# Moving a batch's second-row arithmetic on VectorE, and the loop-count loads on TensorE and ScalarE, in a cross-attention and mixture-of-experts kernel

### What does this kernel compute?

```python
# attention, B=8, F=512 tokens, T=77 keys, D=512
h = jnp.tanh(txt_proj[:, None, :, :] + feat_proj[:, :, None, :] + b)
rho = jnp.einsum('bftd,d->bft', h, w[:, 0])
rho = rho + (1.0 - qm)[:, None, :] * NEG
att = jax.nn.softmax(rho, axis=-1)
txt_h = jnp.einsum('bft,btd->bfd', att, textual_features)
w_s = jnp.tanh(jnp.einsum('bfd,od->bfo', txt_h, Wcw) + bcw)
b_s = jnp.tanh(jnp.einsum('bfd,od->bfo', txt_h, Wcb) + bcb)
x = x + (w_s * features + b_s)              # features = layernorm(x) before
# experts, E=8, top 1, on h = layernorm(x)
idx = jnp.argmax(softmax(h @ gate_w.T + gate_b), axis=-1)
hdn = relu(einsum('ecd,edf->ecf', buf, w1) + b1)
out = (einsum('ecf,efd->ecd', hdn, w2) + b2)[idx, pos] * top_prob * keep
```

### Which lines change?

On VectorE, `second_rows(bb - 1)` of the iterations 1 to 5 moves ahead of the copies of the projected features, of the router rows and of the parts of x; in iteration 6 it stays where it was. On ScalarE and TensorE the two register loads that give a loop's group count and first group are taken out of the loop's function: those of the next batch are done right behind the loop of this one.

```diff
@@ ScalarE
-            def keys(bb):
+            def key_groups(bb):
                 n = act.value_load(ctl[0:1, 0, bb:bb + 1], min_val=1, max_val=NG)
                 k0 = act.value_load(ctl[0:1, 1, bb:bb + 1], min_val=0, max_val=B * NG)
+                return n, k0
+
+            def keys(bb, n, k0):
                 act.wait_ge(s_ffree, DC * (bb + 1))
                 with act.Fori(0, n) as g:
...
+            n, k0 = key_groups(0)
             for bb in range(B):
-                keys(bb)
+                keys(bb, n, k0)
+                if bb + 1 < B:
+                    n, k0 = key_groups(bb + 1)
                 if 1 <= bb < B - 1:
                     score_exp(bb - 1)
@@ VectorE
                 if bb == B - 1:
                     read_counts(B - 2)
+                if 1 <= bb < B - 2:
+                    second_rows(ep, bb - 1)
                 if bb + 2 < B:
                     for c in range(DC):
                         evac_f(bb + 2, c)
...
                 if bb >= B - 2:
                     attend(ep, bb)
-                if 1 <= bb < B - 1:
+                if bb == B - 2:
                     second_rows(ep, bb - 1)
@@ TensorE
-            def scores(bb):
+            def key_groups(bb):
                 n = pe.value_load(ctl[0:1, 0, bb:bb + 1], min_val=1, max_val=NG)
                 k0 = pe.value_load(ctl[0:1, 1, bb:bb + 1], min_val=0, max_val=B * NG)
+                return n, k0
+
+            def scores(bb, n, k0):
                 if bb > 0:
                     pe.wait_ge(s_zs, bb)
                 with pe.Fori(0, n) as g:
...
+            n, k0 = key_groups(0)
             for bb in range(B):
-                scores(bb)
+                scores(bb, n, k0)
+                if bb + 1 < B:
+                    n, k0 = key_groups(bb + 1)
                 if 2 <= bb < B - 1:
                     expert_counts(bb - 2)
```

### What did one profiled run look like?

The page is one execution under the profiler, slowest core; times in us unless marked ns, Lnnn a source line. Parts: engine busy times, 40 slices in busy tenths (PEclk is TensorE's granted clock), DMA queues, the critical chain, the costliest instruction groups (busy, mean ns, idle before and its releaser), DMA issues.

```text
span 1243.8 us, 20236 instructions
## 1 busy us (share of the span) xinstructions
PE 1098.3 (88%) x5953; PEld 872.4 (70%) x5954; DVE 680.0 (55%) x1400; ACT 572.7 (46%) x915; POOL 111.6 (9%) x222
## 2 busy tenths in 40 slices
PE   5888889898884714999999999999999999999995
PEld 5666355455451203888888999888999999988994
DVE  6935161554238053657656545767545644577864
ACT  1254978774876902433343333444333233344441
POOL 0000000122023061000100000100100100010101
PEclk9999999898897756999999999999999999999998
DMA  9730000101003042433423422534422522253430
GB/s 315 294 114 1 0 24 12 69 35 68 34 34 128 8 164 86 154 101 106 148 97 110 137 67 69 193 105 125 147 67 67 175 87 67 67 190 114 148 119 22
DMA packets 79500, 126.50 MB, mean 102 GB/s; under 512 B 7754, under 2 KB 40650, under 8 KB 79462
## 3 DMA queue, kind: packets, MB, share of 16 engines
q1 hardware_dynamic: 68422, 99.92, 24.2%
q0 software_dynamic: 8336, 26.01, 5.7%
q10 hardware_dynamic: 2704, 0.10, 0.2%
HBM read 91.62 MB, written 37.90 MB: 104 GB/s over the span
## 4 chain that ended last, share of the span: by engine, by line
PE 54%; issue 3%; DVE 2%; DMA 2%; ACT 0%; POOL 0%; DVEq 0%; ACTq 0%; POOLq 0%; SPq 0%
PE PS L1305 28%; PE PS L1354 25%; DMA xin<-dispatched 1%; PE PS L1293 1%; DVE hh L1000 1%; DVE y_out L1043 0%; DVE xl L1020 0%; ACT relu_out L616 0%; POOL out_dram L476 0%; DVE y_out L1030 0%; DMA dispatched<-x_all,slot_idx 0%; DVE w2l L991 0%; PE PS L1320 0%; DVE hx L1014 0%; POOL dispatched L465 0%
## 5 line engine op out<-in xcount | busy, mean ns | idle before, releaser
L616 ACT ACTIVATE relu_out<-PS,b1T 128x512 f32<-128x512 f32 (+1 forms) x256 | 137.7, 581 | 431.3 <-PE PS L1305 363.5
L555 ACT ACTIVATE h_ring<-featT,txtT 128x512 f32<-128x512 f32 x400 | 246.8, 708 | 45.4 <-PE PS L1234 39.7
L1305 PE MATMUL PS<-xh,w1h 128*128 (+2 forms) x704 | 234.9, 334 | 9.6 <-DVE xl L1020 5.5
L1305 PE MATMUL PS<-xh,w1l 128*128 (+2 forms) x704 | 233.9, 332 | 0.0
L1305 PE MATMUL PS<-xl,w1h 128*128 (+2 forms) x704 | 233.7, 332 | 0.0
L1000 DVE CAST hh<-relu_out 128x512 fp32r<-128x512 f32 x192 | 82.4, 429 | 250.2 <-ACT relu_out L616 250.2
L1354 PE MATMUL PS<-w2h,hh 128*128 128x512 f32 x506 | 203.0, 401 | 0.0
L1354 PE MATMUL PS<-w2l,hh 128*128 128x512 f32 x506 | 197.9, 391 | 0.0
L1354 PE MATMUL PS<-w2h,hl 128*128 128x512 f32 x506 | 197.6, 391 | 0.0
L1305 PEld LDWEIGHTS PS<-xh,w1h 128*128 128x128 f32 x704 | 133.3, 189 | 20.0 <-issue 12.9
L1305 PEld LDWEIGHTS PS<-xl,w1h 128*128 128x128 f32 x704 | 133.4, 190 | 6.6
(11 more groups left out here) (189 smaller groups left out, 1154.4 us busy)
## 6 DMA issues: line engine op xcount, KB each, us to landing
w1s<-in_L_ffn_w_dram SPq DMA_DIRECT2D x64, 512.0 KB, 4.3
w2s<-in_L_ffn_w_dram SPq DMA_DIRECT2D x64, 512.0 KB, 3.6
dispatched<-blank POOLq DMA_DIRECT2D x1, 10320.0 KB, 33.5
xin<-dispatched SPq DMA_DIRECT2D x7, 1290.0 KB, 7.7
x_all<-in_x_dram SPq DMA_DIRECT2D x8, 1024.0 KB, 16.3
out_dram<-x_all SPq DMA_DIRECT2D x8, 1024.0 KB, 4.2
b2wide<-in_L_ffn_b_dram SPq DMA_DIRECT2D x8, 256.0 KB, 8.4
xin<-dispatched SPq DMA_DIRECT2D x5, 258.0 KB, 3.8
```

The source lines that it names most:

```text
L555: ins = act.activation(h_ring[:, t, c, :], featT[bb % 2][:, c, :], ACT.Tanh, bias=txtT[:, c, bb, ds(g * G + t, 1)])
L616: ins = act.activation(relu_out[:, f, cols], src, ACT.Relu, bias=b1T[:, ds(j * QF + f, 1)])
L1305: ins = pe.matmul(dst, wt[k][:, c, f * P:(f + 1) * P], xt[:, ds(e % 2, 1), c, a:z].rearrange("p k n -> p (k n)"), start=(c == 0 and m == 0 ...
```

### How long did it take before?

| what | value |
|---|---|
| median of three runs (lowest to highest) | 1245.26 us (1243.75 to 1245.49) |
| profiled execution, its own time | 1245.48 us |
| its span in the profile | 1243.8 us |
| mean granted TensorE clock | 0.946 of full |
| TensorE (PE) busy | 1098.3 us, 88% |
| VectorE (DVE) busy | 680.0 us, 55% |
| ScalarE (ACT) busy | 572.7 us, 46% |
| GpSimd (POOL) busy | 111.6 us, 9% |

### What was predicted before the run?

The order of VectorE's work at the head of a batch's loop was taken to bind. Gains of 6.6, 11.9 and perhaps 0.5 us sum to 19 us, less 1 us for later copies: 1227 us predicted, range 1222 to 1234.

### Did it help?

| | before | after |
|---|---|---|
| median, lowest to highest (4 runs each) | 1245.38 us, 1243.75 to 1246.65 | 1225.05 us, 1222.42 to 1225.74 |
| profiled execution: own time, span | 1245.48, 1243.8 us | 1225.05, 1223.3 us |
| mean granted TensorE clock | 0.946 | 0.954 |
| PE, DVE, ACT busy | 1098.3, 680.0, 572.7 us | 1091.9, 680.4, 571.6 us |

What follows compares the result with a forecast made beforehand.

Steps and rivals of the forecast that it cites:

- loops of the batch with two groups and of the three longer ones: Attention part: prompt copy of first scores saves nearly 6.6 us with two groups; ScalarE's idle time, 11.9 us, in longer batches.
- end of a loop to the router products (later copies): VectorE's feature copies start later, at most 0.6 us in each of five iterations; 1 us charged in all.
- router products to the next scores (register loads): Early group-count loads on TensorE and ScalarE count as nothing: TensorE's only move between serial work, ScalarE's first group isn't awaited.
- the rest (the batch of one group, the end): A following batch of one group gains perhaps 0.5 us.
- The stall: At a batch's loop head VectorE copies first scores some 6.6 us late, behind 7.7 us of second rows, delaying second group's scores.
- The slow side: Late gate values or register loads hold VectorE before the feature copies; 7.7 us delays five batches, stall remains: about 1265 us.
- The rest of the way: Dispatch and the experts' loop start when the attention part ends, so they inherit what it gains.

### Why the total was right, and the sum behind it was not

**The main cause.** The kernel became 20 us faster (ratio 0.9832) by two things. VectorE's 7.7 us of second rows no longer stand between a batch's first scores and their copy; this takes TensorE's waiting for that copy from 28.6 to 9.8 us, and the attention part's batch loops, which the copy had held up, are 19.0 us shorter. And TensorE's two register loads no longer stand between the router products and the next scores, which takes the issue time there from 5.5 to 0.2 us. With the second rows moved and the loads left where they were (the move alone) the kernel took 1235.2 us against 1246.6, a gain of 11 us; with the early loads alone 1245.5, no gain; with both about 20.

The terms of the forecast, against TensorE's timelines (us gained, from the first scores to the last expert counts; a loss is negative):

| where | forecast | whole change | move alone |
|---|---|---|---|
| loops of the batch with two groups and of the three longer ones | 6.6 + 11.9 | 19.0 | 18.1 |
| end of a loop to the router products (later copies) | -1 | -1.7 | -1.8 |
| router products to the next scores (register loads) | 0 | 4.8 | -5.2 |
| the rest (the batch of one group, the end) | 0.5 | -0.1 | -0.8 |
| sum | 18 | 22.0 | 10.3 |

**The stall was read rightly, its size in part by luck.** The forecast said that the first scores end 6.6 us before VectorE copies them, that the second rows would fit into the 7.09 us of idle time in front of the feature copies, and that a batch of two groups would gain nearly 6.6 us. The second rows did fit, and that batch's loop, from the first scores to the last, went from 19.06 to 12.38 us; ScalarE's second stall in the three longer batches (4.12, 3.87 and 3.90 us) vanished. But of the 6.6 us TensorE had filled a part with a chunk of the projection, and had waited only 4.59. So 4.5 of the 6.7 us gained are that wait; the other 2.2 came from the second group's transposes and scores, which took 7.90 us before, for most of that time with the clock granted at 1.2 GHz (0.50) behind the wait, and 5.75 us after at 2.4 GHz (1.00), a last wait of 1.07 us for ScalarE included. In all four of these batches TensorE had waited 4.6 to 4.8 us and then took 5.6 to 6.5 us for the second group's 32 products; the forecast has no term for that. That VectorE's place in the queue is the cause, and not the earlier results, was shown by putting 8.11 us of work that nobody reads where the second rows had stood: 1259.6 us, slower than before.

**The step that failed: "The early loads of group counts I take as nothing", since they only move from ahead of one serial work to ahead of another.** They gave 4.8 us with the second rows moved. The two places are not alike. At the head of the loop the loads follow a wait and eight short products, which last 1 us, so that TensorE has nothing left to do while they run: in the kernel before, in the batch of two groups, the products ran from 269.7 to 270.7 us, the loads from 269.4 to 270.6, and the scores began at 271.5. Behind the loop TensorE's queue holds the projection: in the kernel after a load runs at 276.8 us, while the projection that was queued ahead of it runs until 278. The Trainium skill, page "Advanced Engine Details and Errata", section "Sequencer and Instruction Queues", says that engine instructions are pushed into a queue, and that others can be read and queued while a control instruction executes. If a register load counts as a control instruction, which that section does not say, this trace agrees, with that load. Against the move alone the loads are worth 9 us (0.9908 against 0.9832), nearly half of the whole gain, since there they cost 5.2 us more than before. ScalarE's loads are indeed worth nothing: with TensorE's early and ScalarE's late the kernel kept the whole gain (0.9807).

**The charge of 1 us for the later copies was a little small, and left out what the earlier second rows release.** The copies start 0.2 to 0.6 us later in each of five batches, 1.7 us in all. But the store of the finished batch is now issued some 15 us earlier against the router products, and with the loads left at the head of the loop it falls on them, together with the dispatch, at 367 to 388 GB/s. In the batch of two groups the two loads then took 0.89 and 0.99 us in place of 0.31 and 0.58, the scores started 3.1 us behind the start of the router products in place of 1.8, TensorE's issue time grew from 5.5 to 10.4 us in all, and in two batches the granted clock fell to 1.2 GHz behind the gap. With the store held back by some 8 us the loads took 0.56 and 0.31 us, issue time was 6.6 us, and the move alone became 3.4 us faster. So the move alone gave 11 us where the forecast had 18; with the loads early the collision costs nothing, since the whole change with the store held back took as long as without (0.9817 and 0.9832).

**How near the total was.** The forecast's terms add up to 18 us, those measured to 22.0 in the attention part and, by the medians, to 20.3 us in the kernel. The part began 1.5 us later in the execution that was profiled. Of the 4 us between 18 and 22.0 nearly all is the loads' term. The total came near because its largest term, the loops, held to within half a microsecond, and that in part by the clock, on which the forecast had not counted: so far it is luck. The slow side that it named, about 1265 us, is no sum of its rows (7.7 us in five batches would be 38 us), and its condition did not come: in the batch of two groups the second rows started at 250.75 us right behind the step before them, and the feature copies stood right behind them.

**The loads alone** gave nothing for a reason that the forecast could have used: the copy's time hung on VectorE, so the 5.2 us that they saved turned into 5.0 us more waiting.

**The rest of the way** was as forecast: the expert part took the attention part's gain over unchanged (792.4 and 793.0 us).

**What stays open.** Why the loads slow down beside the store is not shown; only that they do, and that the dispatch by itself (153 to 264 GB/s) leaves them at 0.30 to 0.58 us. Nor is it shown why the clock fell behind some gaps and not behind others. The move alone with the store held back (0.9881) and the whole change with it held back (0.9817) lie 8 us apart, 9.1 us in the attention part of the traces: 6.0 us of it stand between router products and scores, and 2.5 us are three batches that ran in part at 1.2 GHz and took 0.8 us longer each.

### What carries over to other kernels?

When an engine's work moves, read not only how late a result is taken up but what the engine that waits does meanwhile, and at what granted clock it goes on. List what its results release (stores, dispatches) and what the transfer will then run beside; a register load on a path without queued work is such a victim. Place register loads where the engine's queue still holds work, not behind a wait that has drained it. And when a change has two parts, price each with the other in place: here one was worth 11 us alone, the other nothing alone, and both 20 us.

### What did the runs show of the hardware?

In these kernels a register load of TensorE took 0.30 to 0.32 us with the DMA idle (the first load of each execution 0.49), 0.30 to 0.58 beside a dispatch at 153 to 264 GB/s, and 0.67 to 0.99 in batches 3 to 5 of the move alone, beside a store and a dispatch at 367 to 388 GB/s. The Trainium skill, page "DMA: Bandwidth & Descriptors", section "Latency and other measured facts", gives a floor of about 600 ns for a `tensor_load`; the loads here, TENSOR_LOAD in the rows, took half of that, so the measurement decides. Behind a wait of 4.59 us of TensorE the granted clock stood at 0.50 and the same 32 products took 6.24 us in place of 3.62. With the second rows moved alone, a gap of 1.05 us ahead of the scores was followed in one batch by the lower granted clock, at which the 32 products took 5.16 us, so that 1.5 us came on top of the gap; in another batch a gap of 2.10 us left the clock at 2.4 GHz.
